# Mixture and router products of the gated x itself, with the token sum as a ninth row of the router's product

## The diff under test

The last norm is no longer applied to x ahead of the products. ScalarE and GpSimd split each block of x as soon as it is gated, and TensorE multiplies that block by the mixture weights and by the router weights, one after the other. The router weights have a ninth column of ones (times the weight scale), so the product's ninth row is the sum of x over features. Mean and deviation are put in afterwards: the mean times each row's weight sum is taken off, the deviation multiplies the logits and, with the softmax, the mixture rows. y is stored as [P, J, 2, NT] instead of [P, 2, J, NT]. One in four of the channel sums goes from ScalarE to VectorE, and so do the gates of 3 of 8 batches (SHARE = 5 stay), with the gate factors copied to PSUM. The weight splits of the mixture and the router come earlier.

```diff
@@ GpSimd
             with pool.Fori(0, J) as m:
-                pool.wait_ge(x3_ready, m + 1)
-                add_sum(3, m, acc_s)
-            low_parts(2 * J, yt)
+                pool.wait_ge(yhi_ready, 2 * J + m + 1)
+                pool.sem_inc(pool_passed, 1)
+                nc.gpsimd.tensor_tensor(part(y, m, 1), blk(x, m), part(y, m, 0), ALU.subtract).then_inc(ylo_ready, 1)
@@ ScalarE
-                    for par in range(2):
-                        act.wait_ge(avg_done, 4 * i + 2 * kind + par + 1)
+                    for par in range(2 - kind):
+                        act.wait_ge(avg_done, 3 * i + 2 * kind + par + 1)
...
-                for b in range(NB):
+                for b in range(SHARE):
...
                 square(3, m, par, sq)
+                nc.scalar.activation(part(y, m, 0), blk(x, m), ACT.Copy).then_inc(yhi_ready, 1)
...
-            split_y(3, 2 * J, yt)
-            act.wait_ge(route_step, 3)
+            act.wait_ge(route_step, 6)
@@ TensorE
-            stats(3, ln[3][0], ln[3][1])
-            pe.wait_ge(w_lo, N_L + 2)
-            product(0, w16[3][:, 0], y, J, y_ready(2)).then_inc(acc_done, 1)
-            pe.wait_ge(up_lo, 3)
-            product(2, wr16, y, J, rows=EH).then_inc(acc_done, 1)
...
+            for j in range(J):
+                for l in range(2):
+                    nc.tensor.matmul(pvo[:, 0:1], mixa[:, l, j, :], ones16[:, 0:1],
+                                     start=(j == 0 and l == 0), stop=(j == J - 1 and l == 1))
+            for l in range(2):
+                mm = nc.tensor.matmul(acc[0:NQ, 3, 0:J * EH], ones16[:, 0:NQ], wr16[:, l, :, 0:EH],
+                                      start=(l == 0), stop=(l == 1))
+            mm.then_inc(mix_summed, 1)
+            pe.wait_ge(sums_kept, 2)
+            for j in range(J):
+                pe.wait_ge(ylo_ready, 2 * J + j + 1)
+                for l in range(2):
+                    for r in range(2 - l):
+                        for h in range(2):
+                            last = j == J - 1 and l == 1
+                            low = nc.tensor.matmul(acc[:, h, 0:NH_TOK], mixa[:, l, j, :], y[:, j, r, half(h)],
+                                                   start=(j == 0 and l == 0 and r == 0), stop=last)
+                            mm = nc.tensor.matmul(acc[0:EH + 1, 2 + h, 0:NH_TOK], wr16[:, l, j, :], y[:, j, r, half(h)],
+                                                  start=(j == 0 and l == 0 and r == 0), stop=last)
+            mm.then_inc(acc_done, 2)
+            token_sums(3, ln[3][0], ln[3][1])
...
+            pe.wait_ge(tok_mean, 4)
+            spread_tokens(0, sco, 0).then_inc(mean_spread, 1)
@@ VectorE
-                        nc.vector.tensor_reduce(
-                            maps[:, 0, kind, one, :].rearrange("p o b -> p (o b)"),
-                            (yt, sq)[kind][:, par, :].rearrange("p (b t) -> p b t", t=NQ), AX.X, ALU.max)\
-                            .then_inc(map_done, 1)
+                        for ch, op in ((0, ALU.max), (1, ALU.add))[:1 + kind * par]:
+                            ins = nc.vector.tensor_reduce(
+                                maps[:, ch, kind, one, :].rearrange("p o b -> p (o b)"),
+                                (yt, sq)[kind][:, par, :].rearrange("p (b t) -> p b t", t=NQ), AX.X, op)
+                        ins.then_inc(map_done, 1)
...
+                rest = slice(SHARE * NQ, NT)
+                for kind, op in enumerate((ALU.mult, ALU.add)):
+                    for par in range(2):
...
+                        nc.vector.tensor_tensor(own, src, scale.unsqueeze(2).to_broadcast([P, NB - SHARE, NQ]), op)\
+                            .then_inc(part_gate, 1)
...
-            moments(3)
...
-            normalise(3, 2 * J, xc, yt)
...
+            moments(3, turned)
+            dve.wait_ge(mean_spread, 4)
+            dve.wait_ge(acc_evac, ACC5 + 2)
+            nc.vector.scalar_tensor_tensor(two(lows[:, :]), sco[:, :, 0:NH_TOK], mix_sum[:, 0:1], two(lows[:, :]),
+                                           ALU.mult, ALU.add).then_inc(acc_evac, 1)
...
+            route(nc.vector.tensor_tensor(rt[0:NQ, :, :], over_batches(route_sum[0:NQ, :]), over_heads(tok[0:NQ, 0, :]),
+                                          ALU.mult))
+            route(nc.vector.scalar_tensor_tensor(rt[0:NQ, :, :], rt[0:NQ, :, :], -1.0 / WS, raw, ALU.mult, ALU.add))
+            dve.wait_ge(tok_rstd, 4)
+            route(nc.vector.tensor_tensor(rt[0:NQ, :, :], rt[0:NQ, :, :], over_heads(tok[0:NQ, 4, :]), ALU.mult))
+            route(nc.vector.tensor_tensor(rt[0:NQ, :, :], rt[0:NQ, :, :], over_batches(router_bias[0:NQ, :]), ALU.add))
```

More of the change, by code:

```diff
@@ L103, in build @@
         (x,), _ = row(region_x, ("x", [P, J, NT], F32))
-        (y,), _ = row(region_y, ("y", [P, 2, J, NT], F16))
+        (y,), _ = row(region_y, ("y", [P, J, 2, NT], F16))
         (yf,), at_sel = row(region_y, ("yf", [P, J, NT], F32))
@@ L144, in build @@
         assert at <= region_y + 2 * J * NT * 2
-        (edge, band), at = row(region_c, ("edge", [P, 2 * EDGE + P], F32), ("band", [P, 2, 3, P], F32))
+        (edge, band, wr32, wr16, ones16, mix_sum, route_sum), at = row(
+            region_c, ("edge", [P, 2 * EDGE + P], F32), ("band", [P, 2, 3, P], F32), ("wr32", [P, J, EH], F32),
+            ("wr16", [P, 2, J, EH + 1], F16), ("ones16", [P, P], F16), ("mix_sum", [P, 1], F32),
+            ("route_sum", [P, EH], F32))
+        assert at <= region_c + 2 * NT * 4
         third, region_d = weights_and_norm("_3", region_c + 2 * NT * 4)
@@ L227, in build @@
         att_ready, sel_ready, gated, x3_ready = sem("att_ready"), sem("sel_ready"), sem("gated"), sem("x3_ready")
+        wr_loaded, wr_hi, wr_lo, mix_summed, sums_kept = (
+            sem("wr_loaded"), sem("wr_hi"), sem("wr_lo"), sem("mix_summed"), sem("sums_kept"))
+        att_kept, part_gate = sem("att_kept"), sem("part_gate")
         head_turned, route_step, route_exp, route_turned = (
@@ L303, in build @@
         HI_LO = ((0, 0), (0, 1), (1, 0))
+        SHARE = 5
         def lo_part(b, j):
@@ L351, in blk, with part @@
             return t[:, j, :] if isinstance(j, int) else t[:, bass.ds(j, 1), :].rearrange("p o t -> p (o t)")
+        def part(t, j, l):
+            return t[:, j, l, :] if isinstance(j, int) else t[:, bass.ds(j, 1), l, :].rearrange("p o t -> p (o t)")
         def two(t):
@@ L366, in build @@
             ("spill", [P, 2, 2, NH_TOK], F32))
-        (sel_head, lows, wr32, wr16, logit, rt, re, rs, rT, lows16), _ = row(
-            region_d, ("sel_head", [P, P], F32), ("lows", [P, NT], F32), ("wr32", [P, J, EH], F32), ("wr16", [P, 2, J, EH], F16),
+        (sel_head, lows, logit, rt, re, rs, rT, lows16), _ = row(
+            region_d, ("sel_head", [P, P], F32), ("lows", [P, NT], F32),
             ("logit", [P, NT], F32), ("rt", [P, NB, EH], F32), ("re", [P, NB, EH], F32), ("rs", [P, 3, NB], F32),
@@ L434, in _ @@
                 sp.wait_ge(ylo_ready, J)
-                sp.dma_start(y_dram[l], y[:, l, :, :]).then_inc(y_stored, 16)
+                sp.dma_start(y_dram[l], y[:, :, l, :]).then_inc(y_stored, 16)
             for i in range(1, QB // 2 - 1):
@@ L572, in _ @@
             sp.dma_start(edge[:, :], a["edge"]).then_inc(edge_loaded, 16)
+            sp.dma_start(wr32[:, :, :], a["wr"]).then_inc(wr_loaded, 16)
             for m in (2, 3):
@@ L585, in _ @@
             sp.wait_ge(x3_ready, J)
-            sp.dma_start(wr32[:, :, :], a["wr"]).then_inc(up_loaded, 16)
             sp.dma_start(sel_head[:, :], a["sel_head"]).then_inc(head_loaded, 16)
             with sp.Fori(0, J) as m:
-                sp.wait_ge(acc_evac, ACC5 + 3 + m)
+                sp.wait_ge(acc_evac, ACC5 + 4 + m)
                 sp.dma_start(out[:, bass.ds(m, 1), :], blk(x, m)).then_inc(out_stored, 16)
@@ L600, in _ @@
             for free, n in ((plo_done, 2), (exp_done, 2), (pv_step, 4), (peak_done, 1), (o_kept, 1), (o_evac, 1),
-                            (st_done, 1), (olo_done, 1), (map_done, 4), (avg_done, 4), (sf_ready, 2), (gated, 2)):
+                            (st_done, 1), (olo_done, 1), (map_done, 4), (avg_done, 3), (sf_ready, 2), (gated, 2)):
                 pool.sem_inc(free, n)
@@ L614, in low_parts @@
                         pool.sem_inc(pool_passed, 1)
-                        nc.gpsimd.tensor_tensor(blk(y[:, 1], m), yt[:, par, :], blk(y[:, 0], m),
+                        nc.gpsimd.tensor_tensor(part(y, m, 1), yt[:, par, :], part(y, m, 0),
                                                 ALU.subtract).then_inc(ylo_ready, 1)
@@ L710, in _ @@
                     pool.wait_ge(map_done, 4 * i + par + 1)
-                    pool.wait_ge(avg_done, 4 * i + par + 1)
+                    pool.wait_ge(avg_done, 3 * i + par + 1)
                     pool.sem_inc(pool_passed, 1)
@@ L717, in _ @@
                     pool.wait_ge(map_done, 4 * i + par + 3)
-                    pool.wait_ge(avg_done, 4 * i + par + 3)
```

(139 more changed lines are left out.)

## The computation

```python
# third block
x = x + attention_like_gate(layernorm(x))      # crucial_features * A_S1 + subcrucial_features * A_S2
# fourth block, y = layernorm(x), no weight, no bias
router_logits = einsum('bsd,hd->bsh', y, Wr) + br          # 8 heads
scores = 8 * softmax(router_logits)
low = einsum('bsd,hrd->bshr', y, A)                        # 8 heads x rank 16 = 128 rows
out = 2 * einsum('bshr,hor,bsh->bso', low, B, scores)
x = x + out
```

## The kernel as it stood

| what | before |
|---|---|
| time, median of 3 | 2366.2 us |
| time of the profiled execution | 2374.5 us |
| its span on the core | 2371.6 us |
| TensorE matmuls busy | 2032.2 us (86%) |
| VectorE busy | 1645.4 us (69%) |
| ScalarE busy | 723.3 us (30%) |
| GpSimd busy | 694.1 us (29%) |
| mean granted TensorE clock | 0.933 |

### Profiler output for the unedited kernel

One profiled execution on the slowest core, in us unless ns is written; L12 is line 12 of the kernel. 1 busy time (PEld: TensorE's weight loads), 2 busy tenths in 40 slices (PEclk: granted clock), 3 DMA queues, 4 the chain that ended last, 5 costly groups with the idle time before them and its releaser, 6 DMA issues.

```text
span 2371.6 us, 33914 instructions
## 1 busy us (share of the span) xinstructions
PE 2032.2 (86%) x11770; PEld 1190.0 (50%) x11770; DVE 1645.4 (69%) x4310; ACT 723.3 (30%) x1575; POOL 694.1 (29%) x566
## 2 busy tenths in 40 slices
PE   2899699999999999999999999897978999950057
PEld 2455355555555555555555555454554555540033
DVE  4878677887978878888698687793555422246783
ACT  3311313223223232232322322332332111138840
POOL 5400012324234242243332422121314110136450
PEclk9999899999999999999999999998988999975578
DMA  5153644224233252343332422553330211100002
GB/s 234 74 220 123 190 135 133 80 64 137 67 79 120 69 142 65 74 127 82 97 94 60 115 73 52 206 191 106 119 115 18 111 69 53 71 0 0 0 3 111
DMA packets 137154, 229.86 MB, mean 97 GB/s; under 512 B 69250, under 2 KB 89986, under 8 KB 132226
## 3 DMA queue, kind: packets, MB, share of 16 engines
q1 hardware_dynamic: 132420, 220.04, 29.9%
q0 software_dynamic: 4608, 8.20, 1.4%
HBM read 191.89 MB, written 26.21 MB: 92 GB/s over the span
## 4 chain that ended last, share of the span: by engine, by line
PE 73%; DVE 12%; ACT 5%; POOL 3%; issue 3%; DMA 2%; ACTq 0%; DVEq 0%; POOLq 0%; SPq 0%
PE acc L1047 18%; PE acc L1088 16%; PE acc L1101 11%; PE acc L1202 8%; PE acc L1113 5%; PE stp L1160 4%; PE pvo L1175 4%; DVE over L1499 4%; PE sco L1140 2%; POOL y L615 2%; POOL acc_s L606 2%; ACT spill L964 1%; PE sco L1186 1%; PE pvo L1021 1%; DMA w<-wkv 1%
## 5 line engine op out<-in xcount | busy, mean ns | idle before, releaser
L1499 DVE TENSOR_SCALAR_CACHE_REDUCE over<-t,best 128x622 f16<-128x622 f32 x640 | 521.6, 852 | 0.9
L1047 PE MATMUL acc<-y,w 128*128 128x400 f16 x2784 | 485.8, 336 | 30.0 <-POOL y L615 28.9
L1088 PE MATMUL acc<-c,wkv 128*128 128x411 f16 x2304 | 429.5, 340 | 20.9 <-DMA c<-latent_split 20.9
L636 POOL TENSOR_TENSOR p<-p,p 128x400 f16<-128x400 f32 (+1 forms) x224 | 218.2, 974 | 674.4 <-ACT p L842 673.9
L1047 PEld LDWEIGHTS acc<-y,w 128*128 128x128 f16 x2784 | 271.8, 99 | 241.2 <-POOL y L615 33.0
L1101 PE MATMUL acc<-wkv,c 128*128 128x384 f16 (+1 forms) x1920 | 345.8, 333 | 0.0
L1088 PEld LDWEIGHTS acc<-c,wkv 128*128 128x128 f16 x2304 | 223.1, 98 | 200.0 <-issue 28.9
L840 ACT ACTIVATE p<-stp 128x400 f32<-128x400 f32 (+1 forms) x224 | 112.5, 502 | 649.8 <-PE stp L1160 647.0
L1101 PEld LDWEIGHTS acc<-wkv,c 128*128 128x128 f16 (+1 forms) x1920 | 189.1, 101 | 131.6 <-issue 18.9
L606 POOL TENSOR_TENSOR acc_s<-acc_s,x 128x800 f32<-128x800 f32 x64 | 129.2, 2019 | 399.5 <-DVE x L1751 260.6
L1591 DVE TENSOR_REDUCE head_max<-sco 100x1 f32<-100x822 f32 x128 | 129.2, 1009 | 72.1 <-PE sco L1140 71.6
(11 more groups left out here) (199 smaller groups left out, 2627.9 us busy)
## 6 DMA issues: line engine op xcount, KB each, us to landing
t<-ctx SPq DMA_DIRECT2D x64, 722.0 KB, 4.4
c<-ctx SPq DMA_DIRECT2D x128, 361.0 KB, 3.7
w_a<-wo SPq DMA_DIRECT2D x32, 768.0 KB, 4.4
w<-w SPq DMA_DIRECT2D x16, 1024.0 KB, 4.8
w<-wq SPq DMA_DIRECT2D x12, 1024.0 KB, 6.7
x<-x SPq DMA_DIRECT2D x5, 1600.0 KB, 10.9
latent_split<-y SPq DMA_DIRECT2D x2, 3200.0 KB, 14.3
c<-latent_split SPq DMA_DIRECT2D x16, 400.0 KB, 6.4
```

The costliest lines, as they stand in the source:

```text
L636: nc.gpsimd.tensor_tensor(p16[0:w, k % 4, 1, :], p32[0:w, k % 2, :], p16[0:w, k % 4, 0, :], ALU.subtract).then_inc(plo_done, 1)
L1047: mm = nc.tensor.matmul(acc[0:rows, bank + h, 0:NH_TOK], wb[:, l, j, :], rhs[:, r, j, half(h)], start=(j == 0 and l == 0 and r == 0), stop ...
L1088: mm = nc.tensor.matmul(acc[:, K_BANK[m] + h, 0:SH], wkv[:, l, j, m * P:(m + 1) * P], c16[:, r, j, half(h, SH)], start=(j == 0 and l == 0 ...
L1499: nc.vector.tensor_scalar(over[:, side, :], t32[:, 2 * (q % TR) + side, NQ:NC], lst[:, side, probe:probe + 1], None, ALU.is_gt, ALU.add, a ...
```

## Forecast, written ahead of the run

The prediction saw the kernel's end as serial: TensorE idle under the gates, then norm, products and softmax in sequence. Removing 66 us, less 4.4 and 9, gives about 53 off; earlier stages add 7: 2366 - 53 + 7 = 2320 us, range 2310 to 2333.

## Timing with the edit

The kernel now needs 1.7% less time.

The changed kernel takes 2326.7 us (median of four runs, 2324.9 to 2330.0), the kernel before in the same comparison 2367.0 us: the ratio is 0.9826, with a 95% interval of 0.9805 to 0.9846, so about 40 us or 1.7% less. The profiled spans are 2371.6 us before and 2328.1 us after, 43.5 us apart.

What follows compares the result with a forecast made beforehand.

Steps and rivals of the forecast that it cites:

- What is prepared ahead: Ahead of the features and gates: copy and sums add 1 us, router weights prepared early add about 1.
- The norm and its products leave the path: Last sum of squares to logits' eviction: 66 us removed, about 4.4 put back for last block's parts and 12 products.
- From the logits to the outputs: Between logits' eviction and output products, 12.7 us before: added corrections, sums and small operations cost about 9 us together.
- The partition sums: Between logits' eviction and output products: the sum of squares over partitions comes in, about 2 us.
- The eviction of lows: Between logits' eviction and output products: this eviction comes in at 1.0 us.
- the mean's spread: Between logits' eviction and output products: spreading the mean comes in at 3.7 us.
- The features: Features stage: VectorE gets 8 reductions and a 2.3 us weight split, becomes the limit; about 2 us more.
- The gates: Gates stage: VectorE and ScalarE both near 8 us a pair of blocks; 3 us more allowed.
- The strongest way to end slower: Gates' loop becomes a chain through VectorE, ScalarE and half-clocked TensorE, some 15 us a pair; whole gain eaten, 2375 us.

## Afterwards

### Why the prediction came out as it did

The prediction was 2320 us, 46 less, in a range of 2310 to 2333; measured were 2326.7 us, 40 less. Direction, main mechanism and range held. But terms of the sum were off, in both directions: gates and last products cost more (8.6 and 3.8 us), features and the way to the outputs less (5.1 and 4 us). In part they cancel, so that the sum is nearer than its parts: that much of the hit is luck. What is prepared ahead, set at 2 us, can't be read off: the features start at 2108 to 2116 us in kernels that are alike up to there.

**Main cause, shown.** In the kernel before TensorE was idle for the 64 us in which x is gated, and the norm, the mixture product and the router product stood behind them: 65.8 us from the last sum of squares to the eviction of the logits. Afterwards that is 8.2 us, as TensorE multiplies the gated blocks under the gates. With TensorE made to wait for all blocks, and nothing else changed, the kernel took 2379.1 us, 10 more than the kernel before the change in the same comparison; by the traces (from the third block's first normalised block to the end) the overlap is worth 49.7 us against a gain of 44.5. With each block's six mixture products ahead of its six router products besides, still without overlap, it took 2356.9 us: this leaves 12 us by the traces (11 by the times), and the overlap is then worth 33. The rival, that the gain comes from moving sums and gates from ScalarE to VectorE, is ruled out: with that undone the kernel still took 2335.0 us, so this part is worth about 8 us (2335.0 against 2326.7, and 8.2 by the traces).

**The norm and its products leave the path: right in kind, one term short.** The prediction took 66 us off and put 4.4 back for the last copy, low part and 12 products. It was 8.2: 24 products were left, not 12, since the last two blocks become ready 1.7 us apart, and they took 7.8 us, at 0.27 us each at full clock and 0.44 in a stretch at half, where the prediction reckoned with 0.17 (each product of 128 weight columns is followed by one of 9). With the six products of each weight tile together the 24 took 6.2 us, but the kernel 2327.1 us, no less than in turn: in that profile the spread of the mean behind them took 1.3 us more, at the lower clock, and why the clock was lower there stays open.

**From the logits to the outputs: 9 us predicted, 5.0 measured.** The partition sums, set at 2 us, lie almost wholly under the eviction of the logits: the transposes after it began 1.4 us behind its start, against 1.0 before. The eviction of lows, set at 1, lies under the sums and the transposes. And the mean's spread took 2.43 us at a granted clock of 0.79, not the 3.7 us of the kernel before, where it ran at 0.50. The last part is chance: the same 16 products took from 2.7 to 3.75 us in the profiles of six variants of the changed kernel.

**The features: 2 us more predicted, 3.1 less measured.** VectorE did become the limit, as predicted (67.8 of 69.2 us). But "2 us more" does not follow from the prediction's own figures: 58.2 us, 8 operations of 1 us and a split of 2.3 are 68.5 us, less than the 72.3 that the stage took before. A pair of blocks has nine operations of 0.98 us on VectorE, which start 0.90 us apart when they follow one another, so that their durations in the trace overlap; the pair took 8.05 us, under the 8.6 that it took before with ScalarE as the limit.

**The gates: this is the step that failed.** The prediction allowed 3 us; it was 11.6. It set VectorE and ScalarE at about 8 us a pair each. ScalarE was busy for less (38.8 us over six pairs, 6.5 each), VectorE for more (58.4 us, 9.7 each), since GpSimd's operations hold VectorE up. A pair took 9.83 us, of which 2.7 are two VectorE operations stretched from 0.98 to 2.18 and 2.51 us by GpSimd's two subtractions. With these cut to 8 of 800 columns, which leaves the low parts of x out of the products, the pair took 7.52 us and the kernel 2310.0. The trace of the kernel before had shown the sign: its multiplications by the gates took 1403 ns in the mean and 2701 at most, against 0.98 us for the same operation undisturbed, with GpSimd's additions beside them. The new sum of x, from the ninth column of ones in the router's weights, spares GpSimd these additions. That is worth 13.0 us by the traces: with them put back, their result unused, the kernel took 2343.8 us.

**The strongest way to end slower** was a gates' loop of 15 us a pair with TensorE at half clock. It did not come: a pair took 9.83 us, and from 2214 to 2273 us TensorE was busy for 46.4 of 59 us and waited for low parts for 12.5; its mean granted clock in the gates' stretch was 0.79. But it was nearer than the prediction says, which priced a pair's 24 products at 4 us at full clock and 8 at half. At the 0.27 and 0.44 us from one to the next that the trace shows they take 6.5 and, by estimate, 10.5 us, and the latter is longer than the pair.

### What to carry to other kernels

Look for the stage in which the engine that follows is idle and ask whether its work can be made independent of the statistic that it waits for; here a linear correction afterwards let 192 products run in time that was free, and that overlap was worth 33 to 50 us against a gain of 44.5. Before moving work to a free engine, see whose operations it will hold up: GpSimd was two thirds idle in the loop, yet each of its 1.7 us subtractions cost VectorE, the full engine, 1.2 to 1.5 us. Price back-to-back operations by the distance of their starts, and a product by the order that it stands in.

### What the runs showed of the hardware

- Alternating weight tiles of 128 and 9 columns, 400 moving columns each, cost 0.27 us a product at full clock; 96 of 8 columns in a row cost 0.17, six and six in turn 0.19. At half clock it was 0.44 us in turn and 0.33 in a row, again 0.10 apart or a little more. The weight load, 0.08 to 0.10 us, is as long as the difference, so it looks as if it were no longer hidden under the product before; that it is this and not another switching cost wasn't told apart. The Trainium skill, "TensorEngine Tiling (Array Packing)", section "Key Properties", states that changing the tiling mode drains TensorE, with which this agrees, if the narrow tile counts as another mode; no run here shows the mode.
- A VectorE operation with two SBUF operands and a GpSimd operation stop each other. VectorE's multiplication by the gates went from 0.98 to at most 2.70 us (beside an addition of GpSimd, in the kernel before), GpSimd's subtraction from 1.70 to 2.44 (with the additions put back). The one large weight split that the change put beside a multiplication of GpSimd in the features took 3.58 us instead of 2.29. The sum of squares, with one operand in PSUM, stayed at 0.98 to 1.00 us.
- The granted clock of a short stretch can differ between kernels that are alike there: the 16 products that spread the mean took 2.43 us at 0.79 in the changed kernel, 2.7 at 0.72 and 3.75 at 0.50 in others. What came just before them, 2.2 us of short products, ran at 0.93 to 1.00 in all of them. What decides it was not found.
